# Weighing V in the attention stage: two fp32 passes, or three f32r matmuls of split operands

## The chip, the cores and the metric

The program runs on one core of a Trainium2 chip. The metric is the device time of that core in microseconds, the median over several executions. Five engines work side by side, each through its own instructions in program order, and wait for each other on semaphores: TensorE (PE in the rows, PEld for its weight loads), VectorE (DVE), ScalarE (ACT), GpSimd (POOL) and SyncE (SP), which here only issues DMAs.

## The reference

Two gated blocks run on `x` (8 sequences, 128 tokens, 512 features) with a context of the same size. The first block is a channel attention and a quantised feed-forward layer; the second is a grouped-query attention with 32 query heads and 8 key/value heads and a feed-forward layer with small expert matrices. The change lies in the second attention, cut here to what matters:

```python
def _L1_xattn_ref(query, key, value, mask, wq, wk, wv, wo):
    # N_Q_HEADS = 32, N_KV_HEADS = 8, D_K = D_V = 128, g = 4
    q, k, v = ...                         # projections, split into heads
    q, k = _rope(q), _rope(k)
    scores = jnp.einsum('bhgqd,bhkd->bhgqk', q.reshape(bs, 8, g, s, 128), k) / scale
    w = jax.nn.softmax(jnp.where(mask, scores, -1e9), axis=-1)
    out = jnp.einsum('bhgqk,bhkd->bhgqd', w, v)
    return out_as_rows @ wo

x = x + jnp.tanh(g_xattn[1]) * _L1_xattn_ref(_layernorm(x), ctx, ctx, mask, wq, wk, wv, wo)
x = x + jnp.tanh(g_ffn[1]) * _L1_ffn_ref(_layernorm(x), W_base, b_base, W_router, b_router, lora_A, lora_B)
```

All of it is float32. The kernel has two ways to multiply at nearly full precision: an fp32 matmul, or `product3`, which takes both operands as a rounded high half and the low half that is left (`_hi`, `_lo`, type f32r) and adds three products: hi*hi, hi*lo and lo*hi.

## The kernel before, in words

The stage at hand is the last one (from line 1040 on). Keys and values of all heads lie ready in DRAM; per group of 4 query heads and one key/value head they come into `kt_sb` and `v_sb`. There are 64 steps: step n handles group n // 8 and batch n % 8. The steps are written out in windows of 16: steps 0 and 1, a hardware loop of three passes of 16 steps (`run_steps`, L1131), and the last window, which also holds the beginning of the closing feed-forward layer. No scheduler reorders anything: each engine has a function `step(k, j, last)`, and its order there is the order on the chip. A step works on several batches at once:

- TensorE: the scores of step n (`scores`), the queries of a unit five steps ahead (`queries`: 12 f32r matmuls of 512 columns), the transposes of the normalised probabilities of step n - 1, the output projection of step n - 2 (12 f32r matmuls), and the weighing of V of step n - 1 (`weigh_v`, L1485): one fp32 matmul of `v_sb` with `pT`, which the chip runs in two passes.
- VectorE: the low half of the output `oT_lo` of step n - 2 (`out_lo`), mask and maximum of step n (`mask_and_max`: `sc_m`, `nmax`), one or two weight halves (`splits`), the reciprocal of the row sums (`recip`), the cosine product of the rotary embedding (`cos_part`), the residual, and the sum of cosine and sine product (`rotate`, L155), which writes the rotated queries.
- ScalarE: weight halves, four exponentials of step n (`exps`), two copies of 64 partitions each that swap the halves of a query head (`swap`, L138 and L139), the copy of the transposed probabilities of step n - 1 out of PSUM (`back`, L1265), and the output's high half (`out_hi`, L1269).
- GpSimd: the normalised probabilities `pn` of step n, and the sine product `r_sin` (`sin_part`, L144), of which both inputs lie in SBUF.
- SP: per group the loads of keys and values, four query weights and four output weights, each behind the step that frees its buffer.

The waits that tie them: `swap` waits for `queries`, `sin_part` and `cos_part` for `swap`, `rotate` for both, `weigh_v` for `back`, `out_hi` for `weigh_v`, `out_lo` for `out_hi`, and `recip` for the exponentials.

Of the kernel before, what the change touches and what calls it, by code (L numbers as in the profile page):

```python
# [14 lines left out]
P = 128  # L15
B = 8
S = 128
# [19 lines left out]
def build(nc, x, ctx_in, mask, g_xattn, g_ffn, w_gate, w_up, w_down, wq, wk, wv, wo,  # L37
# [5 lines left out]
    with root:  # L43
# [3 lines left out]
        def alloc(stack, name, shape, dt):  # L47
            return stack.enter_context(nc.sbuf_tensor(name, shape, dt))
# [991 lines left out]
        with ExitStack() as st:  # L1040
# [10 lines left out]
            rinv = alloc(st, "rinv", [P, R], F32)  # L1051
            pT = alloc(st, "pT", [P, R, S], F32)
            oT_hi = alloc(st, "oT_hi", [P, 2, R, S], F32R)
# [7 lines left out]
            s_wohi, s_wolo = sem("s_wohi"), sem("s_wolo")  # L1061
            s_sc, s_msk, s_mx0, s_mx, s_ex, s_ri, s_nrm = (sem(n) for n in ("s_sc", "s_msk", "s_mx0", "s_mx", "s_ex", "s_ri", "s_nrm"))
            s_pT, s_pTc, s_oT, s_ohi, s_olo, s_o, s_acc = (sem(n) for n in ("s_pT", "s_pTc", "s_oT", "s_ohi", "s_olo", "s_o", "s_acc"))

# [4 lines left out]
            wb_lo = split1[:, 1, :].rearrange("p (c n) -> p c n", c=C)  # L1069
            wr_raw = alloc(st, "wr_raw", [E, D], F32)  # L1070
            ra = alloc(st, "ra", [P, C, NRT], F32)
            ra_hi = alloc(st, "ra_hi", [P, C, NRT], F32R)
# [87 lines left out]
            def _(sp):  # L1160
# [14 lines left out]

                sp.dma_start(wr_raw[:, :], W_router).then_inc(s_dr, 16)
                query_weights(1, R)
                for h in range(2):
                    load_wo(h, 1, h)
                for e in range(E):  # L1180
                    sp.dma_start(ra[:, :, E + e * RANK:E + (e + 1) * RANK],
                                 lora_A[e].rearrange("(c p) r -> p c r", p=P)).then_inc(s_da, 16)
                sp.dma_start(lb[:, :], lora_B.rearrange("e r o -> (e r) o")).then_inc(s_db, 16)
# [15 lines left out]
                with sp.Fori(0, NWIN - 1) as k:  # L1199
                    window(k, False)  # L1200
                window(NWIN - 1, True)
                for b in range(B):
                    sp.wait_ge(s_yo, b + 1)
                    sp.dma_start(out[b], x_res[:, b, :]).then_inc(s_out, 16)
# [3 lines left out]
            def _(pool):  # L1208
                def normalise(n):
# [3 lines left out]
                                       ALU.mult).then_inc(s_nrm, 1)  # L1213

                def step(k, j, last):
                    n = WIN * k + j
                    if with_scores(j, last):
                        normalise(n)
                    for u, *_u in units(k, j, last):
                        sin_part(pool, u)  # L1220
                    if last and j == J_NORM:
                        pool.wait_ge(s_dbias, 32)
                        pool.tensor_tensor(bias_b[:, :], bias_b[:, :], tg[:, 3:4].broadcast_to([P, D]),
                                           ALU.mult).then_inc(s_gbias, 1)
                        pool.wait_ge(s_gbias, 1)
# [23 lines left out]
            def _(act):  # L1249
# [12 lines left out]
                def back(m):  # L1262

                    act.wait_ge(s_pT, m + 1)
                    act.activation(pT[:, :, :], by_chunk(b_pt[:, :]), ACT.Copy).then_inc(s_pTc, 1)  # L1265

# [4 lines left out]
                def step(k, j, last):  # L1271
# [9 lines left out]
                    if last and j == J_ROUTER + 1:  # L1281
                        act.wait_ge(s_rT, 1)
                        act.activation(ra[:, :, 0:E], b_s[(j - 1) % 2][:, 0:C * E].rearrange("p (c e) -> p c e", c=C),
                                       ACT.Copy).then_inc(s_rTc, 1)
# [11 lines left out]
                    if with_scores(j, last):  # L1296
                        exps(n)
                    for u, src, *_u in units(k, j, last):
                        swap(act, u, src)
                    if with_output(j, last) and not early:  # L1300
                        back(n - 1)
                    if last and j == J_BASE:
# [21 lines left out]
            def _(dve):  # L1324
# [15 lines left out]
                def recip(n):  # L1340
                    dve.wait_ge(s_ex, n + 1)
                    need(dve, s_nrm, n)
                    dve.reciprocal(rinv[:, :], rsum[:, :]).then_inc(s_ri, 1)  # L1343

                def out_lo(m, par):
                    dve.wait_ge(s_ohi, m + 1)
                    dve.tensor_tensor(oT_lo[:, par, :, :], by_chunk(b_ot[:, :]), oT_hi[:, par, :, :].bitcast(F32),  # L1347
                                      ALU.subtract).then_inc(s_olo, 1)
# [6 lines left out]
                def step(k, j, last):  # L1355
# [15 lines left out]
                    if with_scores(j, last):  # L1371
                        recip(n)
                    todo = units(k, j, last)
                    for i, (u, src, half, h, _w) in enumerate(todo):
# [94 lines left out]
            def _(pe):  # L1469
# [14 lines left out]

                def weigh_v(m, g2, b):  # L1485
                    pe.wait_ge(s_pTc, m + 1)
                    need(pe, s_olo, m)
                    pe.matmul(b_ot[:, :], v_sb[:, g2, b, :], pT[:, :, :], start=True, stop=True).then_inc(s_oT, 1)  # L1488

# [9 lines left out]
                def step(k, j, last):  # L1499
# [20 lines left out]
                    if last and j == WIN:  # L1520
                        weigh_v(n - 1, (j - 1) // 8 % 2, (j - 1) % 8)
                    if with_projection(j, last):
# [3 lines left out]
                    if with_output(j, last) and not (last and j == WIN):  # L1526
                        weigh_v(n - 1, (j - 1) // 8 % 2, (j - 1) % 8)
                    c = chunk_at(j, last)
# [115 lines left out]
```

## Time and profile before

| what | value |
|---|---|
| median of 3 runs (897.91, 901.89, 897.91) | 897.91 us |
| profiled execution, span | 898.6 us |
| TensorE matmul busy | 778.9 us (87%) |
| TensorE weight loads busy | 594.2 us (66%) |
| VectorE busy | 635.5 us (71%) |
| ScalarE busy | 426.8 us (47%) |
| GpSimd busy | 374.8 us (42%) |

The profiled execution is timed by its span, from the first instruction of the program to the last, 898.6 us; it stands 0.7 us over the median. The page gives the busy time of each engine over the whole span. It is an average over stages that have different limits, so what the change can be worth is read from the attention stage alone. The chain that ended last runs over TensorE for 54% of the span, over ScalarE for 3%, VectorE 2% and GpSimd 1%. `pT` is the name of the copied probabilities in the rows, `c_ot` the PSUM bank of the weighing, `c_s` that of the scores, and `raw` stands for the buffers that hold keys, values and weights in turn.

### The profile page before, as it was taken

Reading aid. Unit: us, or ns where it says so; the run is one execution under the profiler, and the core shown is the slowest. Engines: PE = TensorE matmul, PEld = TensorE weight load, DVE = VectorE, ACT = ScalarE, POOL = GpSimd, SP = SyncE. Lnnn points to the kernel's source line nnn. Section 1 sums busy time; section 2 is a strip of 40 time slices with the busy share of each in tenths; the row PEclk is TensorE's granted clock in tenths of the full one; section 3 lists DMA queues with packets and bytes.
Section 4 is the critical chain, followed back from the end, with each engine's and each line's share of the span. In section 5 each row is a group of like instructions: output and inputs, shape, how many; then the busy total and the mean of one; then the engine's idle time right before and its main releaser. Section 6 shows DMA issues by size and latency. Waiting matters only on the chain.

```text
span 898.6 us, 12223 instructions
## 1 busy us (share of the span) xinstructions
PE 778.9 (87%) x3816; PEld 594.2 (66%) x3824; DVE 635.5 (71%) x1117; ACT 426.8 (47%) x1068; POOL 374.8 (42%) x313
## 2 busy tenths in 40 slices
PE   2678777665666887899999999999999999999998
PEld 2566655554233456677777778777777777777875
DVE  5999979994689774666666666666666666656655
ACT  2443432224334354655555655655556656555520
POOL 2467757864466563523333333222333332234320
PEclk9798999678899798999999999999999999999999
DMA  8533231212500003310310310401203101000002
GB/s 299 188 117 107 89 109 56 79 47 97 161 1 0 1 1 83 101 41 24 82 49 12 105 35 0 117 23 56 60 23 82 47 12 53 19 1 1 1 1 93
DMA packets 52234, 55.60 MB, mean 62 GB/s; under 512 B 7576, under 2 KB 33304, under 8 KB 52192
## 3 DMA queue, kind: packets, MB, share of 16 engines
q1 hardware_dynamic: 52192, 55.09, 19.6%
q8 instruction: 21, 0.34, 0.2%
q14 instruction: 21, 0.17, 0.1%
HBM read 44.59 MB, written 10.49 MB: 61 GB/s over the span
## 4 chain that ended last, share of the span: by engine, by line
PE 54%; ACT 3%; DVE 2%; POOL 1%; issue 1%; DVEq 0%; ACTq 0%; POOLq 0%
PE c_q L168 6%; PE c_q L166 6%; PE c_q L167 6%; PE c_ot L1488 6%; PE c_o L166 6%; PE c_o L167 6%; PE c_o L168 6%; PE c_s L1475 6%; PE c_pt L1482 3%; ACT pr L1258 1%; POOL wo_lo L1243 1%; DVE nmax L1336 0%; ACT pT L1265 0%; DVE oT_lo L1347 0%; PE c_o L1602 0%
## 5 line engine op out<-in xcount | busy, mean ns | idle before, releaser
L1212 POOL TENSOR_TENSOR pn<-pr,rinv 128x512 f32<-128x512 f32 x64 | 66.7, 1042 | 335.6 <-DVE rinv L1343 335.6
L1258 ACT ACTIVATE pr<-sc_m,nmax 128x128 f32<-128x128 f32 x256 | 99.7, 391 | 111.8 <-DVE nmax L1338 111.8
L166 PE MATMUL c_o<-wo_hi,oT_hi 128*128 128x512 f32 x256 | 107.8, 421 | 3.3 <-DVE oT_lo L1347 3.3
L167 PE MATMUL c_o<-wo_lo,oT_hi 128*128 128x512 f32 x256 | 101.9, 398 | 0.0
L168 PE MATMUL c_o<-wo_hi,oT_lo 128*128 128x512 f32 x256 | 101.9, 398 | 0.0
L166 PE MATMUL c_q<-xT_hi,split 128*128 128x512 f32 x240 | 99.6, 415 | 0.0
L168 PE MATMUL c_q<-xT_hi,split 128*128 128x512 f32 x240 | 94.7, 395 | 0.0
L167 PE MATMUL c_q<-xT_lo,split 128*128 128x512 f32 x240 | 94.1, 392 | 0.0
L1475 PEld LDWEIGHTS c_s<-raw 128*128 128x128 f32 x512 | 67.4, 193 | 31.4 <-issue 31.3
L144 POOL TENSOR_TENSOR r_sin<-r_swap,tab 128x512 f32<-128x512 f32 x64 | 82.4, 1287 | 9.3 <-ACT r_swap L139 8.6
L149 DVE TENSOR_TENSOR r_cos<-c_q,tab 128x512 f32<-128x512 f32 x60 | 41.5, 692 | 63.1 <-ACT r_swap L139 63.1
L1269 ACT ACTIVATE oT_hi<-c_ot 128x512 fp32r<-128x512 f32 x64 | 38.3, 599 | 86.1 <-PE c_ot L1488 86.1
L1475 PE MATMUL c_s<-raw 128*128 128x128 f32 x512 | 68.5, 277 | 3.7 <-PEq L794 3.7
L1352 DVE SCALAR_TENSOR_TENSOR x_res<-c_o,tg,x_res 128x512 f32<-128x512 f32 x64 | 48.0, 750 | 31.3 <-PE c_o L168 31.3
L1488 PE MATMUL c_ot<-pT,raw 128*128 128x512 f32 x128 | 66.1, 597 | 2.4 <-ACT pT L1265 2.4
L1020 PE MATMUL b_gu<-wguT,x_qT 128*128 128x512 bf16 (+1 forms) x185 | 45.2, 404 | 26.1 <-DVE inter L879 17.0
L1343 DVE RECIPROCAL rinv<-rsum 128x4 f32<-128x4 f32 x64 | 11.4, 178 | 76.2 <-ACT pr L1258 76.2
L166 PEld LDWEIGHTS c_o<-wo_hi,oT_hi 128*128 128x128 f32 x256 | 48.6, 190 | 13.0 <-DVE oT_lo L1347 3.8
L168 PEld LDWEIGHTS c_o<-wo_hi,oT_lo 128*128 128x128 f32 x256 | 48.6, 190 | 11.8
L167 PEld LDWEIGHTS c_o<-wo_lo,oT_hi 128*128 128x128 f32 x256 | 48.9, 191 | 9.2 <-issue 0.2
L217 ACT ACTIVATE xn<-x_res,rn 128x512 f32<-128x512 f32 x32 | 26.1, 815 | 59.9 <-POOL rn L211 48.6
L1020 PEld LDWEIGHTS b_gu<-wguT,x_qT 128*128 128x128 bf16 x192 | 19.6, 108 | 49.5 <-DVE inter L879 20.2
(258 smaller groups left out, 1939.5 us busy)
## 6 DMA issues: line engine op xcount, KB each, us to landing
raw<-in_L_xattn_wq_dram SPq DMA_DIRECT2D x32, 256.0 KB, 4.8
wo_raw<-in_L_xattn_wo_dram SPq DMA_DIRECT2D x28, 256.0 KB, 2.6
kt_scratch<-k_rot SPq DMA_DIRECT2D x16, 256.0 KB, 2.0
v_scratch<-v_out SPq DMA_DIRECT2D x16, 256.0 KB, 2.3
raw<-kt_scratch SPq DMA_DIRECT2D x8, 512.0 KB, 3.7
raw<-v_scratch SPq DMA_DIRECT2D x8, 512.0 KB, 5.1
raw<-in_L_ffn_w_down_dram SPq DMA_DIRECT2D x8, 344.0 KB, 3.9
raw<-in_L_ffn_w_gate_dram SPq DMA_DIRECT2D x10, 256.0 KB, 4.4
```

Of the source, the lines that this page charges most:

```text
L144: pool.tensor_tensor(by_seq(r_sin[:, :]), by_seq(r_swap[:, :]), over_seqs(sin_t), ALU.mult).then_inc(s_qt2, 1)
L149: dve.tensor_tensor(by_seq(r_cos[:, :]), by_seq(src[:, :]), over_seqs(cos_t), ALU.mult).then_inc(s_qt1, 1)
L166: pe.matmul(out_ap, lhs[0], rhs[0], start=start, stop=False)
L167: pe.matmul(out_ap, lhs[0], rhs[1], start=False, stop=False)
L168: return pe.matmul(out_ap, lhs[1], rhs[0], start=False, stop=stop)
L1020: last = pe.matmul(gu[q % 2][j][:, 0:n], x_qT[:, c, :], wguT[:, j, c, o:o + n], start=(c == 0), stop=(c == C - 1))
L1212: pool.tensor_tensor(pn[:, :, :], pr[:, :, :], rinv[:, :].unsqueeze(2).broadcast_to([P, R, S]), ALU.mult).then_inc(s_nrm, 1)
L1258: last = act.activation(pr[:, h, :], sc_m[:, h, :], ACT.Exp, bias=nmax[:, 1, h:h + 1], scale=L1_SCALE, accum_out=rsum[:, h:h + 1])
L1269: act.activation(oT_hi[:, par, :, :], by_chunk(b_ot[:, :]), ACT.Copy).then_inc(s_ohi, 1)
L1352: dve.scalar_tensor_tensor(x_res[:, b, :], b_o[par][:, :], tg[:, 1:2], x_res[:, b, :], ALU.mult, ALU.add).then_inc(s_acc, 1)
L1475: last = pe.matmul(b_s[par][:, h * S:(h + 1) * S], qT[:, b // 4, h, (b % 4) * S:(b % 4 + 1) * S], kt_sb[:, g2, b * S:(b + 1) * S], start=T ...
L1488: pe.matmul(b_ot[:, :], v_sb[:, g2, b, :], pT[:, :, :], start=True, stop=True).then_inc(s_oT, 1)
```

## The change

The weighing of V becomes a `product3`. For that both operands are split in each step. ScalarE copies the transposed probabilities into `pT_hi`, and VectorE subtracts that from the PSUM bank into `pT_lo` (`back_lo`). ScalarE copies the batch's 128x128 values into `v_hi` (`values_hi`), and GpSimd subtracts that from the values into `v_lo` (`values_lo`); both have two buffers. `weigh_v` waits for `pT_lo` and `v_lo`. On ScalarE, `back` now stands ahead of the swaps in every step. The room for the new buffers comes from two older ones: the router weights lie in `xn`, and the matrix `ra` in the place of the query weights, so that the eight loads of lora_A move behind the last window on SP and two waits for `s_wqlo` are added.

```diff
-            pT = alloc(st, "pT", [P, R, S], F32)
+            pT_hi = alloc(st, "pT_hi", [P, R, S], F32R)
+            pT_lo = alloc(st, "pT_lo", [P, R, S], F32R)
+            v_hi = alloc(st, "v_hi", [P, 2, DH], F32R)
+            v_lo = alloc(st, "v_lo", [P, 2, DH], F32R)
...
-            wr_raw = alloc(st, "wr_raw", [E, D], F32)
-            ra = alloc(st, "ra", [P, C, NRT], F32)
+            wr_raw = xn[0:E, :]
+            ra = raw1[:, C * D:C * D + C * NRT].rearrange("p (c n) -> p c n", c=C)
...
@@ sync
-                for e in range(E):
-                    sp.dma_start(ra[:, :, E + e * RANK:E + (e + 1) * RANK],
-                                 lora_A[e].rearrange("(c p) r -> p c r", p=P)).then_inc(s_da, 16)
...
                 window(NWIN - 1, True)
+                sp.wait_ge(s_wqlo, G * R)
+                for e in range(E):
+                    sp.dma_start(ra[:, :, E + e * RANK:E + (e + 1) * RANK],
+                                 lora_A[e].rearrange("(c p) r -> p c r", p=P)).then_inc(s_da, 16)
@@ gpsimd
+                def values_lo(n, g2, b):
+                    pool.wait_ge(s_vh, n + 1)
+                    pool.tensor_tensor(v_lo[:, b % 2, :], v_sb[:, g2, b, :], v_hi[:, b % 2, :].bitcast(F32),
+                                       ALU.subtract).then_inc(s_vl, 1)
...
                     for u, *_u in units(k, j, last):
                         sin_part(pool, u)
+                    if with_scores(j, last):
+                        values_lo(n, j // 8 % 2, j % 8)
@@ scalar
-                    act.activation(pT[:, :, :], by_chunk(b_pt[:, :]), ACT.Copy).then_inc(s_pTc, 1)
+                    act.activation(pT_hi[:, :, :], by_chunk(b_pt[:, :]), ACT.Copy).then_inc(s_pTc, 1)
+                def values_hi(n, g2, b, kv_ready):
+                    act.wait_ge(s_kv[g2], kv_ready)
+                    need(act, s_vl, n - 1)
+                    act.activation(v_hi[:, b % 2, :], v_sb[:, g2, b, :], ACT.Copy).then_inc(s_vh, 1)
...
                     if with_scores(j, last):
                         exps(n)
+                    if with_output(j, last) and not early:
+                        back(n - 1)
                     for u, src, *_u in units(k, j, last):
                         swap(act, u, src)
-                    if with_output(j, last) and not early:
-                        back(n - 1)
+                    if with_scores(j, last):
+                        values_hi(n, j // 8 % 2, j % 8, 32 * (k + j // 8 // 2 + 1))
@@ vector
+                def back_lo(m):
+                    dve.wait_ge(s_pTc, m + 1)
+                    dve.tensor_tensor(pT_lo[:, :, :], by_chunk(b_pt[:, :]), pT_hi[:, :, :].bitcast(F32),
+                                      ALU.subtract).then_inc(s_pTl, 1)
...
                     if with_scores(j, last):
                         recip(n)
+                    if with_output(j, last):
+                        back_lo(n - 1)
@@ tensor
-                def weigh_v(m, g2, b):
-                    pe.wait_ge(s_pTc, m + 1)
+                def weigh_v(m, b):
+                    pe.wait_ge(s_vl, m + 1)
+                    pe.wait_ge(s_pTl, m + 1)
                     need(pe, s_olo, m)
-                    pe.matmul(b_ot[:, :], v_sb[:, g2, b, :], pT[:, :, :], start=True, stop=True).then_inc(s_oT, 1)
+                    product3(pe, b_ot[:, :], (v_hi[:, b % 2, :], v_lo[:, b % 2, :]),
+                             (pT_hi[:, :, :], pT_lo[:, :, :])).then_inc(s_oT, 1)
```

On ScalarE, a step of the hardware loop before (`sc_m`, `nmax` and `pr` belong to the exponentials, `c_q` is the bank of the queries, `c_pt` that of the transposes):

```order
L1258 ACTIVATE pr,rsum<-sc_m,nmax 128x128 [waits s_nrm,s_mx]
L1258 ACTIVATE pr,rsum<-sc_m,nmax 128x128 x3
L136 REGISTER_ALU
L138 ACTIVATE r_swap<-c_q 64x512 [waits s_qt2,s_qmm]
L139 ACTIVATE r_swap<-c_q 64x512
L1265 ACTIVATE pT<-c_pt 128x512 [waits s_pT]
L1269 ACTIVATE oT_hi<-c_ot 128x512 [waits s_oT]
```

The same place after the change:

```order
L1271 ACTIVATE pr,rsum<-sc_m,nmax 128x128 [waits s_nrm,s_mx]
L1271 ACTIVATE pr,rsum<-sc_m,nmax 128x128 x3
L1278 ACTIVATE pT_hi<-c_pt 128x512 [waits s_pT]
L136 REGISTER_ALU
L138 ACTIVATE r_swap<-c_q 64x512 [waits s_qt2,s_qmm]
L139 ACTIVATE r_swap<-c_q 64x512
L1284 ACTIVATE v_hi<-raw 128x128 [waits s_vl,s_kv1]
L1288 ACTIVATE oT_hi<-c_ot 128x512 [waits s_oT]
```

The copy out of `c_pt` has moved ahead of the two swaps, and the values' high half stands between the swaps and the output's high half.

On GpSimd, a step of the loop and the beginning of the next before (`tab` holds the sine table):

```order
L1212 TENSOR_TENSOR pn<-pr,rinv 128x512 [waits s_pT,s_ri]
L142 REGISTER_ALU
L144 TENSOR_TENSOR r_sin<-r_swap,tab 128x512 [waits s_qrot,s_qswap]
L1212 TENSOR_TENSOR pn<-pr,rinv 128x512 [waits s_pT,s_ri]
L142 REGISTER_ALU
```

The same place after the change, where `raw` is the values' buffer:

```order
L1217 TENSOR_TENSOR pn<-pr,rinv 128x512 [waits s_pT,s_ri]
L142 REGISTER_ALU
L144 TENSOR_TENSOR r_sin<-r_swap,tab 128x512 [waits s_qrot,s_qswap]
L1223 TENSOR_TENSOR v_lo<-raw,v_hi 128x128 [waits s_vh]
L1217 TENSOR_TENSOR pn<-pr,rinv 128x512 [waits s_pT,s_ri]
L142 REGISTER_ALU
L144 TENSOR_TENSOR r_sin<-r_swap,tab 128x512 [waits s_qrot,s_qswap]
```

The subtraction for the values' low half stands directly behind the sine product and waits for ScalarE's copy alone.

On VectorE, from the reciprocal of a step to the mask of the next before:

```order
L1343 RECIPROCAL rinv<-rsum 128x4 [waits s_nrm,s_ex]
L147 REGISTER_ALU
L149 TENSOR_TENSOR r_cos<-c_q,tab 128x512 [waits s_qrot,s_qswap]
L1352 SCALAR_TENSOR_TENSOR x_res<-c_o,tg,x_res 128x512 [waits s_o]
L155 TENSOR_TENSOR raw<-r_cos,r_sin 128x512 [waits s_qt2,s_qt1]
L1347 TENSOR_TENSOR oT_lo<-c_ot,oT_hi 128x512 [waits s_ohi]
L1333 TENSOR_TENSOR sc_m<-c_s,mask_lim 128x512 [waits s_ex,s_sc]
L1336 TENSOR_REDUCE nmax<-sc_m 128x4 [waits s_msk]
```

The same place after the change:

```order
L1365 RECIPROCAL rinv<-rsum 128x4 [waits s_nrm,s_ex]
L1370 TENSOR_TENSOR pT_lo<-c_pt,pT_hi 128x512 [waits s_pTc]
L147 REGISTER_ALU
L149 TENSOR_TENSOR r_cos<-c_q,tab 128x512 [waits s_qrot,s_qswap]
L1380 SCALAR_TENSOR_TENSOR x_res<-c_o,tg,x_res 128x512 [waits s_o]
L155 TENSOR_TENSOR raw<-r_cos,r_sin 128x512 [waits s_qt2,s_qt1]
L1375 TENSOR_TENSOR oT_lo<-c_ot,oT_hi 128x512 [waits s_ohi]
L1353 REGISTER_ALU
L1355 TENSOR_TENSOR sc_m<-c_s,mask_lim 128x512 [waits s_ex,s_sc]
L1358 TENSOR_REDUCE nmax<-sc_m 128x4 [waits s_msk]
```

The low half of the probabilities stands between the reciprocal and the cosine product, with a wait for ScalarE's copy.

## Rows read from the trace of the kernel before

**Rows 1.** Stretches: us, then busy us and instruction count per engine, granted clock, DMA.

```profile
500.00:600.00 100.00, 100.00 (x493) 79.89 (x492) 64.75 (x118) 59.73 (x170) 29.43 (x26) 1.00 0.22 63
```

**Rows 2.** Order of time, PE: start, length, engine, line, operation, tiles, shapes, count.

```profile
514.58 0.39 PE L168 MATMUL c_o<-wo_hi,oT_lo 128*128 128x512 f32 x1
514.81 1.02 PE L1488 MATMUL c_ot<-pT,raw 128*128 128x512 f32 x2
515.67 1.05 PE L1475 MATMUL c_s<-raw 128*128 128x128 f32 x8
```

**Rows 3.** Order of time, ACT, the same step; in brackets the idle time before.

```profile
511.00 0.40 ACT L1258 ACTIVATE pr<-sc_m,nmax 128x128 f32<-128x128 f32 x1 [1.24 <-DVE nmax L1338]
...
512.68 0.60 ACT L138 ACTIVATE r_swap<-c_q 64x512 f32<-64x512 f32 x1
513.28 0.59 ACT L139 ACTIVATE r_swap<-c_q 64x512 f32<-64x512 f32 x1
513.90 0.60 ACT L1265 ACTIVATE pT<-c_pt 128x512 f32<-128x512 f32 x1
```

**Rows 4.** Order of time, DVE, the same step and the next.

```profile
509.36 0.68 DVE L1333 TENSOR_TENSOR sc_m<-c_s,mask_lim 128x512 f32<-128x512 f32 x1
...
516.50 0.69 DVE L1347 TENSOR_TENSOR oT_lo<-c_ot,oT_hi 128x512 fp32r<-128x512 f32 x1
517.11 0.68 DVE L1333 TENSOR_TENSOR sc_m<-c_s,mask_lim 128x512 f32<-128x512 f32 x1
```

**Rows 5.** Order of time, POOL, the same step.

```profile
513.95 1.29 POOL L144 TENSOR_TENSOR r_sin<-r_swap,tab 128x512 f32<-128x512 f32 x1
```

**Rows 6.** Order of time, ACT, a step without swap copies (step 62).

```profile
841.62 0.40 ACT L1258 ACTIVATE pr<-sc_m,nmax 128x128 f32<-128x128 f32 x1 [0.28 <-DVE nmax L1338]
...
843.18 0.57 ACT L1265 ACTIVATE pT<-c_pt 128x512 f32<-128x512 f32 x1
843.66 0.58 ACT L1308 ACTIVATE xT_hi<-c_q 128x512 fp32r<-128x512 f32 x1
```

**Rows 7.** Order of time, POOL and DVE, step 1.

```profile
367.41 1.28 POOL L144 TENSOR_TENSOR r_sin<-r_swap,tab 128x512 f32<-128x512 f32 x1
...
368.79 0.69 DVE L155 TENSOR_TENSOR raw<-r_cos,r_sin 128x512 f32<-128x512 f32 x1 [0.73 <-POOL r_sin L144]
...
369.40 0.68 DVE L1347 TENSOR_TENSOR oT_lo<-c_ot,oT_hi 128x512 fp32r<-128x512 f32 x1
```

**Rows 8.** Order of time, POOL and DVE, step 58.

```profile
812.60 1.29 POOL L144 TENSOR_TENSOR r_sin<-r_swap,tab 128x512 f32<-128x512 f32 x1
...
813.84 1.04 POOL L1223 TENSOR_TENSOR bias_b<-bias_b,tg 128x512 f32<-128x512 f32 x1
...
814.32 1.11 DVE L155 TENSOR_TENSOR raw<-r_cos,r_sin 128x512 f32<-128x512 f32 x1
```

**Rows 9.** Groups, POOL: shapes, count, busy us, mean ns, idle before and its releasers.

```profile
L1212 POOL TENSOR_TENSOR pn<-pr,rinv 128x512 f32<-128x512 f32 x64 | 66.7, 1042 | 335.6 <-DVE rinv L1343 335.6
...
L846 POOL TENSOR_TENSOR i_w<-inter,is_ 128x1376 f32<-128x1376 f32 x8 | 20.1, 2510 | 16.9 <-DVE is_ L262 16.9
```

**Rows 10.** Order of time, DVE: the masks of steps 3, 50, 55 and 58.

```profile
377.67 0.68 DVE L1333 TENSOR_TENSOR sc_m<-c_s,mask_lim 128x512 f32<-128x512 f32 x1
...
741.76 0.68 DVE L1333 TENSOR_TENSOR sc_m<-c_s,mask_lim 128x512 f32<-128x512 f32 x1
...
784.40 0.69 DVE L1333 TENSOR_TENSOR sc_m<-c_s,mask_lim 128x512 f32<-128x512 f32 x1
...
808.01 0.68 DVE L1333 TENSOR_TENSOR sc_m<-c_s,mask_lim 128x512 f32<-128x512 f32 x1
```

**Rows 11.** Order of time, PE, step 59: the weighing of step 58.

```profile
820.84 1.13 PE L1488 MATMUL c_ot<-pT,raw 128*128 128x512 f32 x2 [0.17 <-ACT pT L1265]
```

**Rows 12.** Order of time, SP's DMA issues and an ACT copy, last window.

```profile
762.10 8.40 SPq L1162 DMA_DIRECT2D wo_raw<-in_L_xattn_wo_dram  x2
...
828.07 0.65 ACT L1305 ACTIVATE ra_hi<-ra 128x544 fp32r<-128x544 f32 x1
```

More of the change, by code:

```diff
@@ L1062, in build @@
             s_sc, s_msk, s_mx0, s_mx, s_ex, s_ri, s_nrm = (sem(n) for n in ("s_sc", "s_msk", "s_mx0", "s_mx", "s_ex", "s_ri", "s_nrm"))
+            s_vh, s_vl, s_pTl = sem("s_vh"), sem("s_vl"), sem("s_pTl")
             s_pT, s_pTc, s_oT, s_ohi, s_olo, s_o, s_acc = (sem(n) for n in ("s_pT", "s_pTc", "s_oT", "s_ohi", "s_olo", "s_o", "s_acc"))
@@ L1174, in output_weights @@
                         load_wo(h % 2, g, h)
-                sp.dma_start(wr_raw[:, :], W_router).then_inc(s_dr, 16)
+                sp.dma_start(wr_raw, W_router).then_inc(s_dr, 16)
                 query_weights(1, R)
@@ L1282, in step @@
                         act.wait_ge(s_rT, 1)
+                        act.wait_ge(s_wqlo, G * R)
                         act.activation(ra[:, :, 0:E], b_s[(j - 1) % 2][:, 0:C * E].rearrange("p (c e) -> p c e", c=C),
@@ L1520, in step @@
                     if last and j == WIN:
-                        weigh_v(n - 1, (j - 1) // 8 % 2, (j - 1) % 8)
+                        weigh_v(n - 1, (j - 1) % 8)
                     if with_projection(j, last):
@@ L1526, in step @@
                     if with_output(j, last) and not (last and j == WIN):
-                        weigh_v(n - 1, (j - 1) // 8 % 2, (j - 1) % 8)
+                        weigh_v(n - 1, (j - 1) % 8)
                     c = chunk_at(j, last)
```

## The prediction

> **What bounds the kernel now.** I read the stretches first: in 500 to 600 us TensorE is busy all the time at the full granted clock, 2.4 GHz, while VectorE has a third of the stretch free and GpSimd more than two thirds [rows 1]. This is the attention stage; it begins near 350 us and fills the rest of the span. A saving on TensorE there is therefore worth its full size, for as long as no other chain of the stage takes more than TensorE's own step. That condition is what the prediction turns on, so next I read the order of time of each engine over one step (one batch of one group of heads; step n is the n-th of 64).
>
> TensorE's step: the masks of two neighbouring steps start at 509.36 and 517.11, so a step takes 7.75 us; from step 3 to step 50 the first and the last mask give (741.76 - 377.67) / 47 = 7.747 [rows 4, 10]. The weighing with V, two fp32 passes, holds TensorE from 514.81 to 515.67, 0.86 us; one f32r matmul of 512 columns holds it 0.23 (514.58 to 514.81) [rows 2].
>
> The other chain runs through three engines in program order: mask on VectorE, four exponentials and two swap copies on ScalarE, the sine product on GpSimd, then on VectorE again the rotation, the low half of the output and the next mask. Before, it has slack, since ScalarE idles 1.24 us before the exponentials and VectorE is held by TensorE [rows 3].
>
> **The change, part by part.** *Weighing.* Out go two passes of 0.43, in come three f32r matmuls of 0.23: 0.86 - 0.69 = 0.17 us less per step. TensorE's step becomes 7.58; over 64 steps that would be 10.9 us. Three matmuls between the same neighbours add no wait of their own.
>
> *The copy ahead of the swaps.* Now ScalarE does the exponentials, then the copy, then the swaps. Where no swap follows, the copy begins 1.56 us after the first exponential (841.62 to 843.18) [rows 6], against 1.68 for a swap (511.00 to 512.68) [rows 3]. An instruction next to a swap does not overlap it: swap to swap is 0.60, swap to copy 0.62, both as long as the instruction itself [rows 3]. So I take 0.60 from the copy to the first swap. The swaps start 1.56 + 0.60 = 2.16 after the first exponential instead of 1.68, and everything behind them moves by 0.48.
>
> *The two new waits of the weighing.* The low half of the probabilities is a 128x512 subtraction on VectorE, 0.69 like the low half of the output [rows 4], behind the copy: it ends 1.64 + 1.56 + 0.60 + 0.69 = 4.5 us after the mask. Before, the weighing starts 514.81 - 509.36 = 5.45 after it [rows 2, 4]. So in the steady state this wait costs nothing as long as TensorE is not early by more than 0.9. Queued behind that subtraction on VectorE are the cosine product and the residual; both are ready before the sine product is, which ends later. The high half of V (ScalarE, 128x128, about the 0.40 of an exponential) stands between the swaps and the output's high half, where ScalarE waits for TensorE anyway; the 1.24 idle covers it, and without that cover it would cost its 0.40 per step.
>
> *The low half of V, on GpSimd, directly behind the sine product.* No GpSimd row has 128x128 operands. Between 128x512 at 1.04 and 128x1376 at 2.51 an element costs 1.47 / 864 = 1.70 ns, and 0.17 is left as fixed [rows 9]; with two full operands, as in the sine product's 1.29 [rows 5], an element costs (1.29 - 0.17) / 512 = 2.2 ns, so 128 elements take 0.17 + 0.28 = 0.45. This is an estimate; the ends are nothing and 1.04, the shortest 128x512 row. I take 0.45, since the fixed part comes out small in rows of the same engine. GpSimd itself has the time. But the rotation on VectorE, with two SBUF inputs, becomes ready at the same moment, and the trace shows such a meeting: a GpSimd product runs 813.84 to 814.88 behind the sine product, starting 0.05 before that one's end, and the rotation that starts at 814.32 lasts 1.11 instead of 0.69, ending 0.55 after the product [rows 8].
>
> The Trainium skill, "SBUF — State Buffer", section "Who interferes with whom", says that a VectorE instruction with two SBUF inputs contends with a GpSimd instruction that reads SBUF, and that the second to issue is blocked until the first is done. The row agrees that it is held, but not that its whole duration follows: 0.55 of 0.69 does. By the page's words each step would be 0.14 longer than I take, some 8 us over the stage; the measured 0.55 stands in the sum.
>
> *The loop, from mask to mask.* Mask to exponentials 1.64 [rows 3, 4]; to the copy 1.56 [rows 6]; to the swaps 0.60; to the sine product 1.27 (512.68 to 513.95) [rows 3, 5]; its length 1.29: 6.36 us. Then, with nothing in the way, rotation after 0.10 (367.41 + 1.28 to 368.79), 0.61 to the output's low half [rows 7], 0.61 to the mask [rows 4]: 7.68. With the low half of V in the way: it runs from 6.31 to 6.76, the rotation ends at 7.31, the output's low half starts 0.08 before that end (369.40 against 369.48) [rows 7], the mask 0.61 later: 7.84. Before, without copy and low half of V, the same loop is 7.68 - 0.48 = 7.20, under TensorE's 7.75. Afterwards it is over both 7.58 and 7.75. TensorE then stands still some 0.26 in each step, before the weighing.
>
> *The last window.* Four steps there split a chunk of the base weights: one more 0.61 on VectorE before the output's low half, 7.84 + 0.61 = 8.45. Steps 50 to 55 take 784.40 - 741.76 = 42.64 before [rows 10]; after, 4 x 8.45 + 7.84 = 41.64. Steps 55 to 58: 23.61 before [rows 10], 3 x 7.84 = 23.52 after. From step 59 on there are no swaps and TensorE has its own queue of base products; it waited for the copy alone in two weighings, that of step 58 (820.84, idle 0.17, released by the copy) [rows 11] and that of the last step. Both now wait for 0.7 more, the new subtraction.
>
> *Moved loads.* The eight small loads of lora_A leave the start of the stage and stand on SP's queue behind the last output weights, issued by 762.10 + 8.40 = 770.5; what needs them starts at 828.07 [rows 12]. 57 us hide them; the output stores queue behind them only at the end of the kernel. Router rows and lora_A in older buffers: nothing. The first three steps have their own waits in both directions; I take nothing, within 1 us.
>
> **The sum**, against the profiled span of 898.6, which lies 0.7 over the median of 897.91; what lies around the span is not touched, so the difference goes on the median. Steps 3 to 50: 47 x (7.84 - 7.747) = +4.4. Steps 50 to 55: -1.0. Steps 55 to 58: -0.1. Two weighings that wait: +1.4. Six triples in the stretch where TensorE binds: 6 x -0.17 = -1.0. Together +3.7: **901.6 us**.
>
> **Rivals.** *The rotation gets through.* If the low half of V is out of the way within 0.28 us, or takes the port only after the rotation, the loop is 7.68: 47 x -0.07 = -3.3; steps 50 to 55: 4 x 8.29 + 7.68 - 42.64 = -1.8; 55 to 58: -0.6; +1.4; -1.0: -5.3, 892.6. For it: small operands. Against it: GpSimd starts its next instruction 0.05 before the end of the sine product, the rotation comes 0.10 after it.
>
> *The matmuls decide.* If the swap overlaps the copy as the copy of the base input does, 0.48 after it (843.18 to 843.66) [rows 6], and the rotation gets through as well, the loop is 7.56 and TensorE's 7.58 binds: 47 x -0.167 = -7.8; -2.4 (4 x 8.17 + 7.58); -0.9; +1.4; -1.0: -10.7, 887.2. Against it: no instruction beside a swap overlaps it in rows 3.
>
> *Slower.* The low half of V has a large fixed part. Each 0.1 us over 0.45 moves the rotation and with it every mask of the 55 steps that have a swap and run by the loop: 5.5 us. At 0.75, the middle between my value and the upper end, it is +3.7 + 16.5: 918. It decides the sign from 0.38 us on, where the sum is zero. For it: no row of that size. Against it: the two sizes of rows 9 leave only 0.17 fixed.
>
> **How the numbers follow.** The loop with the blocked rotation: 0.55, its own range 898 to 906 (0.08 us in the loop's sum, over 55 steps). The rotation gets through: 0.20. The matmuls decide: 0.08. Slower: 0.12, and 0.05 for what I don't see. The range, 890.5 to 908, holds the first case whole, nearly all of the second and the cheap end of the slower one. About 0.5% (4.5 us) is what a measurement of this kernel can tell from no change: under 893.4 lies 0.12 of the second case and the third; over 902.4 two fifths of the first and the slower case. Faster 0.22, same 0.42, slower 0.36.
>
> **What would show it.** Right: masks 7.8 to 7.9 apart, the rotation over 0.8 us long with the low half of V beside it, TensorE idle before the first matmul of the weighing and released by the low half of the probabilities, the weighing's three matmuls 0.23 apart. The second case shows the rotation at 0.69 and masks 7.68 apart; the third no idle time on TensorE; the slower one a GpSimd row well over 0.45. Wrong altogether would be the prediction if masks were apart by TensorE's own step, or if the wait before the weighing were released by the low half of V.

## The result, and the profile after

The changed kernel takes 906.58 us (median of five executions, 906.38 to 909.28) against 899.25 us of the kernel before on the same chip (five, 897.91 to 901.89). The ratio is 1.0081, 95% interval 1.0057 to 1.0106: slower by 0.6 to 1.1%. The profiled execution has a span of 904.8 us against 898.6, so the traces have 6.2 us to explain; the forecast was 3.7.

The stretch that [rows 1] shows of before, after the change (busy us and count of PE, PEld, DVE, ACT, POOL, then granted clock and DMA):

```profile
500.00:600.00 100.00, 99.65 (x500) 80.18 (x500) 74.54 (x130) 60.20 (x177) 34.94 (x39) 1.00 0.21 60
```

TensorE still reads as almost fully busy. That is misleading: the profile models the ends of matmuls, and a short pause hides under them. The chain that ended last (shares of the span) tells more, with the page's group of the rotations (count, busy us, mean ns, idle time before and what ended it):

```profile
DVE 27%; ACT 22%; issue 7%; PE 5%; POOL 0%; DVEq 0%; ACTq 0%; POOLq 0%
...
L155 DVE TENSOR_TENSOR raw<-r_cos,r_sin 128x512 f32<-128x512 f32 x64 | 54.5, 852 | 9.3 <-POOL r_sin L144 4.6
```

Before, the chain ran over TensorE for 54% of the span; now it runs over VectorE and ScalarE, and TensorE has 5%. The rotation takes 852 ns in the mean instead of 711.

One step in order of time, all engines (start, length; answers to [rows 2 to 5]):

```profile
511.36 0.68 DVE L1355 TENSOR_TENSOR sc_m<-c_s,mask_lim 128x512 f32<-128x512 f32 x1
...
513.00 0.40 ACT L1271 ACTIVATE pr<-sc_m,nmax 128x128 f32<-128x128 f32 x1 [2.28 <-DVE nmax L1360]
...
514.57 0.57 ACT L1278 ACTIVATE pT_hi<-c_pt 128x512 fp32r<-128x512 f32 x1
...
515.16 0.59 ACT L138 ACTIVATE r_swap<-c_q 64x512 f32<-64x512 f32 x1
515.17 0.69 DVE L1370 TENSOR_TENSOR pT_lo<-c_pt,pT_hi 128x512 fp32r<-128x512 f32 x1 [0.30 <-ACT pT_hi L1278]
...
515.56 0.40 PE L168 MATMUL c_o<-wo_hi,oT_lo 128*128 128x512 f32 x1
515.96 0.47 PE L166 MATMUL c_ot<-pT_hi,v_hi 128*128 128x512 f32 x1
516.27 0.39 PE L167 MATMUL c_ot<-pT_lo,v_hi 128*128 128x512 f32 x1
...
516.43 1.28 POOL L144 TENSOR_TENSOR r_sin<-r_swap,tab 128x512 f32<-128x512 f32 x1 [0.44 <-ACT r_swap L139]
...
517.68 0.46 POOL L1223 TENSOR_TENSOR v_lo<-raw,v_hi 128x128 fp32r<-128x128 f32 x1
...
517.82 0.87 DVE L155 TENSOR_TENSOR raw<-r_cos,r_sin 128x512 f32<-128x512 f32 x1
...
518.61 0.68 DVE L1375 TENSOR_TENSOR oT_lo<-c_ot,oT_hi 128x512 fp32r<-128x512 f32 x1
...
519.21 0.68 DVE L1355 TENSOR_TENSOR sc_m<-c_s,mask_lim 128x512 f32<-128x512 f32 x1
```

The loop of the prediction can be read down these rows. Mask to exponentials 1.64, to the copy 1.57, to the first swap 0.59, to the sine product 1.27; then the low half of V (`v_lo`) starts 1.25 later and ends at 518.14, the rotation starts 0.14 behind its start, lasts 0.87 and ends at 518.69, 0.55 after it; the output's low half, and the next mask 7.85 us after the first. TensorE's pause is in the starts, not in the busy share: the matmul before the weighing starts at 515.56, and 0.23 later the next could start; it starts at 515.96, 0.10 after the end of `pT_lo` (515.17 + 0.69). The one behind it follows 0.31 later instead of 0.23. Together that is 0.25 us per step.

The masks that answer to [rows 10], VectorE:

```profile
377.88 0.68 DVE L1355 TENSOR_TENSOR sc_m<-c_s,mask_lim 128x512 f32<-128x512 f32 x1
...
746.79 0.68 DVE L1355 TENSOR_TENSOR sc_m<-c_s,mask_lim 128x512 f32<-128x512 f32 x1
...
788.36 0.68 DVE L1355 TENSOR_TENSOR sc_m<-c_s,mask_lim 128x512 f32<-128x512 f32 x1
...
811.87 0.68 DVE L1355 TENSOR_TENSOR sc_m<-c_s,mask_lim 128x512 f32<-128x512 f32 x1
```

| stretch | before | after | difference | forecast |
|---|---|---|---|---|
| to mask 3 | 377.67 | 377.88 | +0.2 | 0, within 1 |
| mask 3 to 50 | 364.09 | 368.91 | +4.8 | +4.4 |
| mask 50 to 55 | 42.64 | 41.57 | -1.1 | -1.0 |
| mask 55 to 58 | 23.61 | 23.51 | -0.1 | -0.1 |
| mask 58 to the end | 90.6 | 92.9 | +2.3 | +0.4 |

Most of the last row is one step: of the 2.3 us, step 60 has 1.67 and step 61 has 0.71 (8.12 instead of 7.41); the other steps and what follows the last mask cancel to within 0.1. Order of time on VectorE and GpSimd in step 60, before:

```profile
828.75 0.85 DVE L1383 TENSOR_TENSOR ra_lo<-ra,ra_hi 128x544 fp32r<-128x544 f32 x1 [0.20 <-ACT ra_hi L1305]
...
828.98 1.76 POOL L1230 TENSOR_TENSOR x_res<-x_res,bias_b 128x512 f32<-128x512 f32 x1
```

And after, with the masks around them and the base product of TensorE:

```profile
828.32 0.68 DVE L1355 TENSOR_TENSOR sc_m<-c_s,mask_lim 128x512 f32<-128x512 f32 x1
...
833.32 1.28 POOL L1243 TENSOR_TENSOR x_res<-x_res,bias_b 128x512 f32<-128x512 f32 x1
833.39 1.80 DVE L1413 TENSOR_TENSOR ra_lo<-raw,ra_hi 128x544 fp32r<-128x544 f32 x1
...
835.11 0.68 DVE L1436 TENSOR_TENSOR xT_lo<-c_q,xT_hi 128x512 fp32r<-128x512 f32 x1
...
835.85 0.50 PE L166 MATMUL c_q<-split,xT_hi 128*128 128x512 f32 x1 [0.63 <-DVE xT_lo L1436]
...
838.16 0.68 DVE L1355 TENSOR_TENSOR sc_m<-c_s,mask_lim 128x512 f32<-128x512 f32 x1
```

`ra_lo` and GpSimd's sum on `x_res` meet in both kernels. Before, `ra_lo` starts first, by 0.23: it lasts 0.85, and the sum is the one that is stretched, to 1.76, where nobody waits for it. After, the low half of V stands ahead of the sum on GpSimd and the new subtraction ahead of `ra_lo` on VectorE; the sum starts first, by 0.07, and `ra_lo` lasts 1.80, with the base inputs' low half and TensorE waiting behind it. The step takes 9.84 us where before it took 8.17 (masks 824.40 and 832.57), 1.67 more.

The start of the stage has a loss that the first row of the table hides. Order of time, VectorE and TensorE, step 1 after the change:

```profile
365.02 0.66 DVE L1370 TENSOR_TENSOR pT_lo<-c_pt,pT_hi 128x512 fp32r<-128x512 f32 x1
...
365.82 0.47 PE L166 MATMUL c_ot<-pT_hi,v_hi 128*128 128x512 f32 x1 [4.51 <-DVE pT_lo L1370]
...
366.89 1.91 PE L1505 MATMUL c_s<-raw 128*128 128x128 f32 x8
```

The first weighing waits 4.51 us for the low half of the probabilities of step 0 (before 0.69). That subtraction stands behind the reciprocal, which waits for the exponentials of the next step. After the pause the eight score matmuls take 1.91 instead of 1.05 [rows 2]: the granted clock of 360 to 370 us is 0.83, so part of that stretch ran at 1.2 instead of 2.4 GHz. It is offset because mask 1 is 1.2 us earlier (experiment 4 shows why).

### The profile page after: what moved, and what is told of

Its sections match the earlier page's. It is cut to its first block, busy times and chain, and to the rows that moved or that the text cites. A ratio compares the mean times of both kernels' runs of the same rounds, so it can differ in the third digit from the quotient of the medians.

```text
span 904.8 us, 12621 instructions
## 1 busy us (share of the span) xinstructions
PE 783.0 (87%) x3888; PEld 601.6 (66%) x3888; DVE 682.1 (75%) x1181; ACT 438.5 (48%) x1132; POOL 400.8 (44%) x377
## 4 chain that ended last, share of the span: by engine, by line
DVE 27%; ACT 22%; issue 7%; PE 5%; POOL 0%; DVEq 0%; ACTq 0%; POOLq 0%
ACT pr L1271 10%; DVE nmax L1358 5%; DVE x_res L1380 5%; DVE oT_lo L1375 5%; DVE r_cos L149 4%; DVE sc_m L1355 4%; ACT r_swap L139 4%; ACT r_swap L138 4%; ACT pT_hi L1278 3%; DVE nmax L1360 1%; DVE raw L155 1%; DVE stats L196 1%; PE c_o L1634 0%; PE c_s L1505 0%; PE c_q L166 0%
## 5 line engine op out<-in xcount | busy, mean ns | idle before, releaser
L1020 PE MATMUL b_gu<-wguT,x_qT 128*128 128x512 bf16 (+1 forms) x192 | 50.1, 423 | 20.6 <-DVE inter L879 13.3
L155 DVE TENSOR_TENSOR raw<-r_cos,r_sin 128x512 f32<-128x512 f32 x64 | 54.5, 852 | 9.3 <-POOL r_sin L144 4.6
L1370 DVE TENSOR_TENSOR pT_lo<-c_pt,pT_hi 128x512 fp32r<-128x512 f32 x64 | 44.2, 691 | 20.5 <-ACT pT_hi L1278 20.5
L168 PEld LDWEIGHTS c_q<-xT_hi,split 128*128 128x128 f32 x240 | 45.4, 189 | 10.4
```

The costliest lines, as they stand in the source:

```text
L155: dve.tensor_tensor(qT[:, half, h, :], r_cos[:, :], r_sin[:, :], ALU.add).then_inc(s_qrot, 1)
L168: return pe.matmul(out_ap, lhs[1], rhs[0], start=False, stop=stop)
L1020: last = pe.matmul(gu[q % 2][j][:, 0:n], x_qT[:, c, :], wguT[:, j, c, o:o + n], start=(c == 0), stop=(c == C - 1))
```

## Experiments

Each ratio is to the kernel before, run on the same chip. "After" in a diff is the changed kernel.

**1. Low half of V behind the rotation.** GpSimd waits for the rotation of the step before it starts `v_lo`.

```diff
 if with_scores(j, last):
+    for u, *_u in units(k, j, last)[-1:]:
+        pool.wait_ge(s_qrot, u + 1)
     values_lo(n, j // 8 % 2, j % 8)
```

> GpSimd makes the low half of V only once the rotation of the step is done; nothing else changes. The loop theory (copy, swaps, sine product, blocked rotation, output's low half, mask decide the step): the rotation is back at 0.69, the masks stand 7.68 apart instead of 7.84 in 47 steps and 8.28 instead of 8.44 in the four with base weights, so 47 x 0.16 + 8 x 0.16 = 8.8 us less than the changed kernel, about 897.6. TensorE still waits for the low half of the probabilities, 0.1 per step. Rival (the new wait for the low half of the probabilities sets the step by itself): masks stay 7.84 apart, 906. Rival (TensorE's own matmuls set it): 906 as well, and no idle time on TensorE.

Measured: 897.18 us, ratio 0.9978 (0.9964 to 0.9992). Order of time, VectorE and GpSimd:

```profile
512.79 0.69 DVE L155 TENSOR_TENSOR raw<-r_cos,r_sin 128x512 f32<-128x512 f32 x1
...
513.56 0.46 POOL L1223 TENSOR_TENSOR v_lo<-raw,v_hi 128x128 fp32r<-128x128 f32 x1 [0.88 <-DVE raw L155]
...
514.00 0.68 DVE L1357 TENSOR_TENSOR sc_m<-c_s,mask_lim 128x512 f32<-128x512 f32 x1
```

The rotation has its 0.69 again and ends before `v_lo` starts; the masks are 7.66 to 7.68 us apart (7.83 at the two wraps of the hardware loop). Where `v_lo` stands is the whole of the slowdown and 2 us more. The instruction itself, still there, adds nothing to the 7.68 that the loop gives without it.

**2. Without the low half of the probabilities; with fp32 passes.** Two kernels. The first leaves `pT_lo` out and gives the high half to the second matmul (it computes something else and shows only times); the second weighs by one fp32 matmul of `v_sb` with `pT_hi` (so the weights are rounded) and keeps all else of the change.

```diff
-    product3(pe, b_ot[:, :], (v_hi, v_lo), (pT_hi, pT_lo))
+    product3(pe, b_ot[:, :], (v_hi, v_lo), (pT_hi, pT_hi))        # first; back_lo left out
+    pe.matmul(b_ot[:, :], v_sb[:, g2, b, :], pT_hi, start=True, stop=True)   # second
```

> Leaves out the low half of the probabilities: VectorE doesn't make it, the weighing waits for the copy alone, and its second matmul reads the high half again, so three matmuls remain. Loop theory: this subtraction and this wait are not on the loop, the masks stay 7.84 apart; only the two weighings near the end gain 0.7 each and the base products of the last steps move a little, 903 to 905.5. Rival (the wait for the low half of the probabilities decides): TensorE runs at its own 7.58, 47 x 0.26 + 8 x 0.3 = 14.6 us less, 892.

> Everything of the change stays (halves, waits, order), but the weighing itself is again two fp32 passes of V and the copied probabilities (rounded to f32r, so its value differs a little). Loop theory: TensorE's own step is 7.75 again, still under the loop's 7.84, so the three f32r matmuls have bought nothing in the steady steps: masks 7.84 apart, and only the stretch from step 59 on loses 6 x 0.17 = 1.0: 907.4. Rival (the matmuls' saving is in the time and something else costs more): 47 to 64 x 0.17 more, 914.5 to 917.5.

Measured: 907.42 us without `pT_lo`, ratio 1.0087 (1.0070 to 1.0105), and 906.83 us with the fp32 passes, ratio 1.0082 (1.0062 to 1.0103). In both, the masks of nearly all steady steps stay 7.82 to 7.86 apart. Without `pT_lo` the weighing starts 3.87 instead of 4.60 after the mask, and nothing comes of it, so the wait that releases TensorE in the trace is not the one that sets the step. With the passes back, the time is that of the changed kernel: in this order the three matmuls buy nothing. Nor do they buy the 1.0 us that was expected from step 59 on: from mask 58 to the end it is 92.9 us with either.

The first missed its 903 to 905.5, which counted on a gain in the tail. There step 59 took 10.09 us: the transposes of the base input began 5.42 after the mask (827.62 - 822.20), against 3.05 in the changed kernel. TensorE and VectorE without `pT_lo`:

```profile
822.34 0.79 PE L166 MATMUL c_o<-wo_hi,oT_hi 128*128 128x512 f32 x1 [2.90 <-DVE oT_lo L1375]
...
827.62 0.94 PE L1585 MATMUL c_q<-tab,xn 128*128 128x128 f32 x4
...
836.85 0.73 DVE L1411 TENSOR_TENSOR ra_lo<-raw,ra_hi 128x544 fp32r<-128x544 f32 x1 [0.40 <-ACT ra_hi L1327]
```

The same place of TensorE in the changed kernel:

```profile
820.91 0.50 PE L166 MATMUL c_o<-wo_hi,oT_hi 128*128 128x512 f32 x1 [2.18 <-DVE oT_lo L1375]
```

With its weighing done earlier, TensorE paused 2.90 us instead of 2.18 for the output's low half. Behind that pause the granted clock of 820 to 830 us is 0.66 (1.00 in the changed kernel): part of it ran at 1.2 GHz, and the 12 output matmuls ahead of the transposes stand 0.43 apart instead of 0.23. That makes the 2.4 us between 5.42 and 3.05. In step 60, without `pT_lo` ahead of it, `ra_lo` takes 0.73, and the step 8.25 instead of 9.84. So in the tail, unlike in the steady steps, the place of `pT_lo` matters.

**3. The copy behind the swaps again.** The changed kernel with the order of the kernel before on ScalarE.

```diff
+for u, src, *_u in units(k, j, last):
+    swap(act, u, src)
 if with_output(j, last) and not early:
     back(n - 1)
-for u, src, *_u in units(k, j, last):
-    swap(act, u, src)
```

> Only the copy of the transposed probabilities goes back behind the swaps; the rest is the changed kernel. Loop theory: the copy now starts 4.5 after the mask, its low half ends at 5.85, the cosine product, the residual, the rotation, the output's low half and the next mask queue behind it on VectorE at 0.6 to 0.67 each: masks 8.27 apart instead of 7.84, (47 + 3) x 0.43 + 5 x 0.44 = 23.7 more than the changed kernel, 930. So the copy's new place is needed, though it lengthens the way to the swaps. Rival (the copy ahead of the swaps is what costs the 0.48, and without it the swap chain is at 7.36, under TensorE's 7.58): 14 us less than the changed kernel, 892.

Measured: 930.19 us, ratio 1.0341 (1.0309 to 1.0372). Order of time, VectorE:

```profile
516.21 0.68 DVE L1355 TENSOR_TENSOR sc_m<-c_s,mask_lim 128x512 f32<-128x512 f32 x1
...
521.38 0.69 DVE L1370 TENSOR_TENSOR pT_lo<-c_pt,pT_hi 128x512 fp32r<-128x512 f32 x1 [1.67 <-ACT pT_hi L1278]
...
523.25 0.68 DVE L155 TENSOR_TENSOR raw<-r_cos,r_sin 128x512 f32<-128x512 f32 x1
...
524.45 0.68 DVE L1355 TENSOR_TENSOR sc_m<-c_s,mask_lim 128x512 f32<-128x512 f32 x1
```

The step takes 8.24. Here the loop is another one: `pT_lo` comes 5.17 after the mask, and cosine product, residual and rotation stand behind it on VectorE. The rotation is at its plain 0.68, since `v_lo` has ended before it, at 522.50. So the move of the copy is no detail: without it the change costs 24 us more.

**4. The rotation behind the next mask.** On VectorE the rotation of a step moves behind the mask and maximum of the next, where VectorE waits for ScalarE: in the changed kernel, and by itself in the kernel before. A third kernel has the copy ahead of the swaps by itself in the kernel before (the reverse of experiment 3's edit).

```diff
 if with_scores(j, last):
     mask_and_max(n, j % 2, j % 8)
+if j >= 1:
+    for u, src, half, h, _w in units(k, j - 1, last)[-1:]:
+        rotate(dve, u, half, h)
...
-    for u, src, half, h, _w in todo[-1:]:
-        rotate(dve, u, half, h)
```

> The rotation moves on VectorE behind the next step's mask and maximum, where GpSimd is idle; all else as in the changed kernel. Loop theory: copy, swaps and sine product are no longer on the way from mask to mask; what is left is mask, exponentials, copy, low half of the probabilities, weighing, output's halves, mask: 4.59 + 0.96 + 0.6 + 0.6 = 6.8, under TensorE's 7.58, which now decides: 47 x 0.26 + (41.57 - 4 x 8.02 - 7.58) + 3 x 0.26 = 14.9 less than the changed kernel, about 891.5, and 6 us less than the kernel before. Rival (the wait for the low half of the probabilities decides): masks 7.84 apart, 906. Rival (shared port): the rotation meets another GpSimd instruction and is stretched there, 897 to 902.

> The kernel before with nothing but the late rotation (behind the next step's mask and maximum). Loop theory: TensorE's 7.75 decides there, its chain of swaps has 0.5 to spare, so the order alone buys nothing: within 1.5 us of the kernel before. Rival (the late rotation is a gain of its own, not one that uncovers the three matmuls): 6 us or more below the kernel before.

> The kernel before with nothing but the copy ahead of the swaps. Loop theory: the swap chain grows to 7.68, still under TensorE's 7.75, so the steady steps stay at 7.75; the four steps with base weights come down from 8.68 to 8.28: 1.6 us less than the kernel before. Rival (the move costs its 0.48 per step by itself): 20 us and more above.

Measured: changed kernel with the late rotation 890.77 us, ratio 0.9894 (0.9869 to 0.9918); kernel before with it 895.62, ratio 0.9949 (0.9930 to 0.9968); kernel before with the copy moved 897.83, ratio 0.9981 (0.9964 to 0.9998). Order of time in the first of them:

```profile
506.40 0.68 DVE L1355 TENSOR_TENSOR sc_m<-c_s,mask_lim 128x512 f32<-128x512 f32 x1
...
507.92 0.69 DVE L155 TENSOR_TENSOR raw<-r_cos,r_sin 128x512 f32<-128x512 f32 x1
...
511.62 0.39 PE L168 MATMUL c_o<-wo_hi,oT_lo 128*128 128x512 f32 x1
511.85 0.40 PE L166 MATMUL c_ot<-pT_hi,v_hi 128*128 128x512 f32 x1
512.08 0.39 PE L167 MATMUL c_ot<-pT_lo,v_hi 128*128 128x512 f32 x1
...
513.38 0.69 DVE L1375 TENSOR_TENSOR oT_lo<-c_ot,oT_hi 128x512 fp32r<-128x512 f32 x1 [0.58 <-ACT oT_hi L1288]
...
513.98 0.68 DVE L1355 TENSOR_TENSOR sc_m<-c_s,mask_lim 128x512 f32<-128x512 f32 x1
```

The step is 7.58, the three matmuls of the weighing 0.23 apart with no pause ahead of them, and VectorE waits 0.58 for ScalarE before the output's low half. That is TensorE's own step, the 7.58 of the prediction's second rival; the chain that ended last is 53% TensorE again. The moved copy alone was worth 0.2%, as expected: three of the four steps with a chunk of the base weights take 8.27 instead of 8.68. The steady ones take 7.66 at first and 7.75 later, while TensorE's weighings are 7.75 apart all along: the masks run ahead at the loop's pace until TensorE holds them.

The kernel before was expected to stay within 1.5 us with the late rotation, and gained 4.6. Its steady steps are 7.75 as said; the gain is at the two ends. Mask 3 comes at 373.92 instead of 377.67 (0.6 of that lies ahead of the first mask, where the order is the same), and step 58 takes 8.11 instead of 9.01: the rotation of [rows 8], 1.11 long beside the bias product, no longer stands ahead of the next mask. The start, GpSimd and VectorE, in the kernel before:

```profile
360.20 5.97 POOL L1243 TENSOR_TENSOR wo_lo<-raw,wo_hi 128x512 fp32r<-128x512 f32 x4
360.34 1.69 DVE L155 TENSOR_TENSOR raw<-r_cos,r_sin 128x512 f32<-128x512 f32 x1 [0.75 <-POOL r_sin L144]
...
361.96 0.68 DVE L1333 TENSOR_TENSOR sc_m<-c_s,mask_lim 128x512 f32<-128x512 f32 x1
```

With the late rotation, VectorE:

```profile
358.91 0.68 DVE L1333 TENSOR_TENSOR sc_m<-c_s,mask_lim 128x512 f32<-128x512 f32 x1
...
360.84 0.68 DVE L155 TENSOR_TENSOR raw<-r_cos,r_sin 128x512 f32<-128x512 f32 x1
```

Before, GpSimd's four subtractions for the output weights start 0.14 ahead of the rotation, which takes 1.69, with mask 1 behind it. So mask 1 is late in the kernel before too, by an accident of the same kind. In the changed kernel `v_lo` slips in between and the rotation loses only 0.18 there, which is why the start came out even.

**5. Out of the way at both ends.** Experiment 4's changed kernel with `ra_hi` four and `ra_lo` three steps earlier, the latter in step 57 behind mask and maximum (the diff shows `ra_lo` alone); then also with the first `pT_lo` ahead of the weight's low half and the reciprocal in step 1.

```diff
+if last and j == J_ROUTER + 3:
+    dve.wait_ge(s_rahi, 1)
+    dve.tensor_tensor(ra_lo, ra, ra_hi, ALU.subtract)          # was at J_BASE
...
+early = isinstance(k, int) and j == 1 and not last
+if early:
+    back_lo(n - 1)                                             # was behind recip(n)
```

> The kernel with the late rotation, and the two halves of the matrix ra made three to four steps earlier, the low half where GpSimd is idle. In the changed kernel the low half of ra, with two SBUF inputs, takes 1.80 in step 60 beside a GpSimd sum, and TensorE's base product waits 0.9 behind it. Theory (that meeting is the part of the tail that was not forecast): masks of steps 60 and 61 come 1.2 us closer together, 1 us less than the late rotation alone, some 9 to 10 under the kernel before. Rival (the tail is lengthened by the pairs of halves themselves): the same time as the late rotation alone.

> e8 with one more move, in step 1 alone: on VectorE the low half of the probabilities of step 0 stands right behind the mask and the rotation, ahead of the weight's low half and of the reciprocal, which waits for the exponentials of step 1. In e8 the copy it needs has ended at 360.54 while the subtraction starts at 362.42 and releases TensorE at 363.21, after 3.31 us without work. Theory (this queue alone makes the long wait): the first weighing starts near 361.4, 1.8 earlier; the normalised probabilities of step 1 wait for GpSimd's four subtractions of the output weights until 364.7 as before, so part of the gain can be lost there: 885 to 886.5. It also shortens the idle time after which TensorE ran at the lower level in some executions, so the spread should be smaller. Rival (the wait on GpSimd gives all of it back): 886.9, as e8.

Measured: 886.93 us, ratio 0.9858 (0.9834 to 0.9882), and with both moves 885.51, ratio 0.9850 (0.9823 to 0.9877). Both beat the kernel before and the changed one; between the two the intervals don't decide. Order of time in the first, TensorE and VectorE:

```profile
363.21 0.47 PE L166 MATMUL c_ot<-pT_hi,v_hi 128*128 128x512 f32 x1 [3.31 <-DVE pT_lo L1370]
...
363.98 1.05 PE L1506 MATMUL c_s<-raw 128*128 128x128 f32 x8
...
787.45 0.72 DVE L1399 TENSOR_TENSOR ra_lo<-raw,ra_hi 128x544 fp32r<-128x544 f32 x1
```

`ra_lo` takes 0.72, and step 60 is 8.12 instead of the 9.84 that experiment 4's kernel still had. That is 1.7 of the 3.8 us between the two medians; 1.2 had been expected of the step. The expected 9 to 10 us under the kernel before became 13.3, more than this move explains. In the stage, the two profiles differ otherwise at its start, where the two kernels are the same: from mask 0 to mask 3 it is 23.77 us here and 26.39 there. Both let TensorE pause 3.3 us before the first weighing, but here the scores behind it took 1.05 (granted clock 1.00 in 360 to 370 us), there 1.91 (0.68). One profile of each doesn't say which is usual, so what `ra_lo` alone is worth is known from step 60 and not from the medians.

With the second move, TensorE and GpSimd:

```profile
361.74 0.47 PE L166 MATMUL c_ot<-pT_hi,v_hi 128*128 128x512 f32 x1 [1.57 <-DVE pT_lo L1370]
...
365.02 1.04 POOL L1217 TENSOR_TENSOR pn<-pr,rinv 128x512 f32<-128x512 f32 x1
```

The weighing starts at 361.74, 1.5 earlier, after 1.57 us of pause. But the probabilities of step 1 wait for GpSimd's subtractions until 365.02, as expected, and masks 1 to 3 take 14.71 instead of 15.31 us: 0.6 of it is kept. The spread of the executions did not shrink, as had been expected: 884.01 to 889.68, against 884.63 to 889.42.

## Why the prediction was right, point by point

- *TensorE bounds, unless another chain is longer than its step.* Right, and the condition decided it. With the chain out of the way (experiment 4) TensorE's step is 7.58 to 7.61, 7.59 in the mean; the forecast was 7.58.
- *Copy to swaps 0.60, low half of V 0.45, rotation ending 0.55 after it.* Measured 0.59, 0.46 and 0.55. The value of 0.45, the one without a row of its own, was the term with the widest bounds; the fixed part of GpSimd's instruction is small.
- *The loop, 7.84.* Measured 7.83 to 7.85 in nearly every step. Experiment 1 takes out the one link that was said to lift it over TensorE's old step, and gets the 7.67 that the first rival gave for that case (7.68). The Trainium skill, "SBUF — State Buffer", section "Who interferes with whom", has the second to issue blocked until the first is done. The trace agrees on which of the two is held, in both directions (`ra_lo` starts first before, the sum after), but not that all of it follows: behind the other's end come 0.55 of the rotation's 0.69, 0.59 of `ra_lo`'s 0.72 and 1.14 of the sum's 1.28.
- *The low half of the probabilities costs nothing in a step.* It ends 4.50 after the mask (forecast 4.5), and leaving it out changed no steady step by more than 0.02.
- *Mask 3 to 50, +4.4.* Measured +4.8. Of the 0.4 between them, 0.3 are two wraps of the hardware loop, where a step took 8.00 instead of 7.84.
- *First three steps, nothing within 1 us.* The number held (+0.2) by luck: a first weighing that is 3.4 us later (365.82, before 362.38 by the trace) and a mask 1 that is 1.2 earlier end in the same mask 3, and the prediction had neither.
- *The tail, +1.4 and -1.0.* This is the part that failed: +2.3. The prediction counted TensorE's waits there and not the queues of VectorE and GpSimd. With `pT_lo` ahead of `ra_lo` and `v_lo` ahead of the sum, the two changed places in their meeting: 1.67 in step 60. The moved buffers, which the prediction took at nothing, are not at fault: the loads were hidden, and without `pT_lo`, with lora_A in the same place, `ra_lo` takes 0.73 (experiment 2). With `ra_lo` moved, step 60 takes 8.12 (experiment 5). Step 61 has 0.71 more; it takes 7.55 without `pT_lo`. The two terms did not come as summed either. The weighings of step 58 and of the last step start 0.78 and 0.37 later behind the last mask ahead of them (4.60 instead of 3.82, 10.79 instead of 10.42), but step 59 grew by 0.17 and what follows mask 63 not at all; and the six triples saved nothing, since the fp32 passes give the same 92.9 (experiment 2).
- *Slower, by a larger low half of V.* Not so, with 0.45 to 0.49 in every step.

So in the steady steps the mechanism was the forecast one and its size too; the misses are the tail and the wraps: +3.7 forecast, +6.2 in the spans, +7.3 in the medians. With 906.58 the time lies just past the 898 to 906 of the prediction's first case, though inside its range, and "same", its likeliest outcome with 0.42, did not come: 0.8% is more than the 0.5% that it set for telling a difference.

## What to carry to other kernels

When a change shortens the engine that bounds a stage, first add up the loop of the others from row to row, with what each new instruction stands next to: 0.17 us taken from TensorE was worth nothing while a 0.46 us instruction on an idle engine stood ahead of the wrong neighbour. The VectorE instruction with two SBUF inputs did better where GpSimd waits; moving the rotation by a few places was worth 4.6 us in the kernel before, and with it the edit was worth 4.9 more (895.62 to 890.77), where without it the edit cost 7.3. And look at the two ends of a stage by themselves: step 60 alone cost 1.67, as much as some 17 steady steps at 0.10.

## What was not expected of the hardware

- Who starts first decides which engine pays: 0.23 us ahead, `ra_lo` took 0.85 and GpSimd's sum 1.76; 0.07 behind, it took 1.80 and the sum 1.28. By itself it takes 0.72.
- TensorE paused 3.3 us in two kernels and came back at the full granted clock in one (1.00) and partly at the lower level in the other (0.68). After 2.90 us in experiment 2 it was partly at the lower level too (0.66), which cost 2.4 us in one step; after 2.18 at the same place in the changed kernel it was not (1.00).
- A step 0.25 us longer than TensorE's own (7.84, 7.59 in experiment 4) leaves TensorE at 99.65 busy us of 100. The starts of its instructions show it, the busy share doesn't.
